# A transformer block with six feed-back layers: a new order on all engines, with the feed-forward part one turn later

## The edit

The feed-forward part, the output projection ahead of it included, now runs in the turn after the next (lag 2), and so does the loop's last turn. GpSimd's list starts in another place of the turn, so its lags are one higher for the same time. The upper part of x is written by one ScalarE copy for a pair instead of one for an item, and the lower part is made by one GpSimd subtraction for a pair instead of two on VectorE. The two reciprocals of an item's halves become one, behind both row sums. Every engine has a new list, and the banks a new table; the squares go alternately to two buffers in the order in which they are made. The operations and their sizes are the same otherwise. The diff is cut: the wait values that follow from the new lists, the rows of the bank table and the rest of ScalarE's list are left out.

```diff
@@ -20,8 +20,8 @@
 UP_TILES = [[(GATE, 0), (GATE, 1)], [(GATE, 2), (VALUE, 2)], [(VALUE, 0), (VALUE, 1)]]
 RAW_SLOTS = 4
 PAIRS, LAYER_PAIRS = N // 2, NB // 2
-LAST = 1
-SPLIT_LAG = 0
+LAST = 2
+HIGH_LAG, LOW_LAG = 0, 1
 START = 16
 GB = 4
 CROSS_HEADS = 16
...
         add_done, qk_ready, P_ready = sems("add_done", 4), sems("qk_ready", 4), sems("P_ready", 2)
         ss_ready, W_split = sem("ss_ready"), sem("W_split")
-        POOL_SEMS = add_done + qk_ready + P_ready + [ss_ready, W_split]
-
-        x_read = (v_full[0], v_full[0])
+        POOL_SEMS = add_done + qk_ready + P_ready + [ss_ready, W_split, xs_split]
@@ -200,14 +200,32 @@
                  "up": lambda k: [[gelu_done], [hh_ready], [hh_ready]][k],
                  "down": lambda k: [h_ready]}
         BANK_USERS = [
-            [("turn_p", 1, 1, 1), ("values", 0, 1, 1), ("turn_qk", 1, 0, 0), ("turn_qk", 3, 0, 0), ("scores", 0, 1, 0)],
-            [("chunk", 2, 1, 0), ("up", 2, 0, 1), ("values", 1, 0, 0)],
-            [("values", 0, 0, 1), ("turn_p", 0, 1, 1), ("v", 1, 0, 0), ("scores", 0, 0, 0), ("turn_qk", 0, 1, 0), ("turn_p", 1, 0, 0)],
-            [("chunk", 0, 0, 0), ("chunk", 0, 1, 0), ("turn_qk", 2, 0, 0), ("turn_qk", 1, 1, 0)],
-            [("chunk", 1, 0, 0), ("chunk", 1, 1, 0), ("turn_qk", 0, 0, 0), ("scores", 1, 0, 0), ("v", 0, 1, 0)],
-            [("chunk", 3, 0, 0), ("xc", 0, 0, 1), ("up", 0, 0, 1), ("turn_qk", 3, 1, 0), ("turn_qk", 2, 1, 0), ("turn_p", 0, 0, 0)],
-            [("values", 1, 1, 1), ("Wo", 0, 0, 1), ("v", 0, 0, 0), ("v", 1, 1, 0), ("scores", 1, 1, 0)],
-            [("chunk", 2, 0, 0), ("chunk", 3, 1, 0), ("up", 1, 0, 1), ("down", 0, 0, 1)]]
+            [("turn_qk", 2, 0, 1), ("chunk", 1, 0, 0), ("scores", 0, 1, 1), ("values", 0, 0, 1), ("turn_p", 0, 1, 1), ("turn_qk", 1, 0, 0)],
+            [("turn_qk", 0, 0, 1), ("turn_qk", 0, 1, 1), ("turn_qk", 2, 1, 1), ("chunk", 3, 0, 0), ("chunk", 0, 1, 0)],
+            [("turn_qk", 3, 0, 1), ("up", 1, 0, 2), ("v", 1, 0, 0), ("v", 0, 1, 0)],
+            [("Wo", 0, 0, 2), ("scores", 1, 1, 1), ("v", 0, 0, 0), ("turn_p", 1, 1, 1), ("values", 0, 1, 1)],
+            [("scores", 1, 0, 1), ("chunk", 2, 1, 0)],
+            [("xc", 0, 0, 2), ("turn_qk", 3, 1, 1), ("up", 0, 0, 2), ("turn_p", 1, 0, 1), ("values", 1, 0, 1), ("chunk", 3, 1, 0)],
+            [("scores", 0, 0, 1), ("turn_p", 0, 0, 1), ("chunk", 1, 1, 0), ("v", 1, 1, 0)],
+            [("chunk", 0, 0, 0), ("turn_qk", 1, 1, 1), ("chunk", 2, 0, 0), ("up", 2, 0, 2), ("down", 0, 0, 2), ("values", 1, 1, 1)]]
+
...
+
+        def squares_before(c, r):
+
+            at = square_place(c, r)
+            turns, place = divmod(at - 2, len(SQUARE_TURNS))
+            before, of, lag = SQUARE_TURNS[place]
+            return before, of, SQUARE_TURNS[at][2] - lag + turns
+
+        def square_out(c, r):
+            return sq[:, square_place(c, r) % 2]
 
         def bank_place(kind, k, r):
             return next((b, users, place) for b, users in enumerate(BANK_USERS) for place, user in enumerate(users)
@@ -371,6 +386,12 @@
 
             def step(it, on, splitting):
 
+                def x_rest(lag):
+                    pair = it - lag
+                    pool.wait_ge(xsh_ready, n_(pair) + 1)
+                    pool.sem_inc(wait_met, 1)
+                    nc.gpsimd.tensor_tensor(xsl[:], shifted_pair(pair), xsh[:], ALU.subtract).then_inc(xs_split, 1)
+
                 def add(c, lag, r):
                     n = (it - lag) * 2 + r
                     pool.wait_ge(rot_done[c], n_(n) + 1)
...
                     n = (it - lag) * 2 + r
-                    pool.wait_ge(rs_done[e], n_(n) + 1)
+                    pool.wait_ge(rs_done, n_(n) + 1)
                     nc.gpsimd.tensor_tensor(P[:, r, e], P[:, r, e], spread(rs[:, r, e], 8, DH),
                                             ALU.mult).then_inc(P_ready[e], 1)
 
                 def split_low():
-                    pair = it - SPLIT_LAG
+                    pair = it - LOW_LAG
                     lower_part(pair + LAYER_PAIRS, pair % LAYER_PAIRS)
 
+                if on(2):
+                    normalise(3, 2, 0)
+                    bound_norms(2, 1)
+                if on(1):
+                    x_rest(1)
+                if on(2):
+                    normalise(0, 2, 0)
+                    add(0, 2, 1)
+                    normalise(1, 2, 1)
+                    add(3, 2, 1)
+                    normalise(0, 2, 1)
+                    normalise(3, 2, 1)
+                    add(2, 2, 1)
+                    normalise(2, 2, 1)
+                if on(1):
+                    add(0, 1, 0)
+                if on(2):
+                    divide(0, 2, 0)
+                    divide(1, 2, 0)
                 if splitting:
                     split_low()
                 if on(1):
-                    divide(1, 1, 1)
-                    divide(0, 1, 1)
-                if on(0):
-                    add(1, 0, 0)
-                    add(0, 0, 0)
-                    bound_norms(0, 0)
-                    add(3, 0, 0)
-                    normalise(1, 0, 0)
-                    add(2, 0, 0)
-                    normalise(0, 0, 0)
-                    normalise(3, 0, 0)
-                    normalise(2, 0, 0)
-                    add(1, 0, 1)
-                    bound_norms(0, 1)
-                    add(0, 0, 1)
-                    add(3, 0, 1)
-                    normalise(1, 0, 1)
-                    normalise(3, 0, 1)
-                    add(2, 0, 1)
-                    normalise(2, 0, 1)
-                    normalise(0, 0, 1)
-                    divide(1, 0, 0)
-                    divide(0, 0, 0)
+                    add(1, 1, 0)
+                    add(2, 1, 0)
+                if on(2):
+                    divide(1, 2, 1)
+                    divide(0, 2, 1)
+                if on(1):
+                    bound_norms(1, 0)
+                    add(3, 1, 0)
+                    normalise(1, 1, 0)
+                    normalise(2, 1, 0)
+                    add(1, 1, 1)
 
             pool.wait_ge(in_ready, 16 * N_INPUTS)
             pool.sem_inc(c_ctx, START)
...
             def step(it, on, splitting):
 
-                def x_parts(lag, r):
-                    n = (it - lag) * 2 + r
-                    act.wait_ge(h_ready, n_(it - lag) + 1)
-                    act.wait_ge(x_read[r], n_(n) - 1)
-                    nc.scalar.copy(xsh[:, r], shifted_x(it - lag, r)).then_inc(xsh_ready, 1)
+                def x_parts(lag):
+                    pair = it - lag
+                    act.wait_ge(h_ready, n_(pair) + 1)
+                    act.wait_ge(x_read[0], n_(pair * 2) - 1)
+                    act.wait_ge(x_read[1], n_(pair * 2))
+                    act.sem_inc(wait_met, 1)
+                    nc.scalar.copy(xsh[:], shifted_pair(pair)).then_inc(xsh_ready, 1)
 
@@ -619,66 +650,72 @@
                     act.wait_ge(w1_loaded, pair // LAYER_PAIRS * 32 + START)
                     upper_part(pair + LAYER_PAIRS, pair % LAYER_PAIRS)
 
-                if on(0):
-                    x_parts(0, 0)
-                    x_parts(0, 1)
-                if on(1):
-                    v_out(0, 1, 1)
+                if on(2):
+                    p_out(0, 2, 1)
+                if on(1):
+                    square(2, 1, 1)
+                    norms(1, 0)
+                    square(0, 1, 1)
+                    v_out(1, 1, 0)
+                    square(3, 1, 1)
+                if on(2):
+                    o_out(1, 2, 1)
+                    o_out(0, 2, 1)
+                if on(1):
+                    v_out(1, 1, 1)
+                if on(0):
+                    x_parts(0)
+                if on(1):
+                    keys(0, 1, 0)
+                    norms(1, 1)
                 if splitting:
                     split_high()
                 if on(1):
+                    v_out(0, 1, 1)
+                if on(0):
+                    square(0, 0, 0)
+                if on(1):
+                    queries(1, 1, 0)
+                if on(2):
+                    deviations(2)
+                if on(1):
+                    queries(0, 1, 0)
+                if on(0):
+                    square(1, 0, 0)
...
@@ -752,16 +789,11 @@
 
             def step(it, on, splitting):
 
-                def x_rest(lag, r):
-                    n = (it - lag) * 2 + r
-                    dve.wait_ge(xsh_ready, n_(n) + 1)
-                    nc.vector.tensor_tensor(xsl[:, r], shifted_x(it - lag, r), xsh[:, r], ALU.subtract).then_inc(xs_split, 1)
-
                 def squares(c, lag, r):
@@ -800,8 +832,13 @@
                     dve.wait_ge(exp_done[e], n_(n) + 1)
                     dve.wait_ge(P_ready[e], n_(n) - 1)
                     nc.vector.tensor_reduce(psum[:, r, e], P[:, r, e], AX, ALU.add).then_inc(sum_done[e], 1)
-                    dve.wait_ge(sum_done[e], n_(n) + 1)
```

(260 more changed lines are left out.)

87 lines of the change are left out of this document (14 added, 73 removed).

## What the kernel has to compute

```python
x = x + tanh(g_xattn) * cross_attention(layernorm(x), ctx)
y = layernorm(x)
for i in range(6):
    t = shift_tokens(y)                     # the upper 64 features come from the token before
    q, k, v = split(t @ Wqkv[i], 3)         # 16 heads of 64
    q, k = l2norm(q) * q_scale[i], l2norm(k) * k_scale[i]
    q, k = rotary(q), rotary(k)             # a straight product and one with swapped halves, added
    # windows of 32 tokens, each sees itself and the window before
    o = softmax(mask(q @ k.T * 8)) @ v
    y = o @ Wo[i] + y
    xn = layernorm(shift_tokens(y)) * ln_g[i] + ln_b[i]
    a, gate = split(xn @ W1[i] + b1[i], 2)
    y = a * gelu(gate) @ W2[i] + b2[i] + y
out = x + tanh(g_ffn) * y
```

## Baseline

| | before |
|---|---|
| time, median of 3 runs | 1667.87 us (1664.49 to 1669.25) |
| span of the profiled execution | 1664.0 us |
| TensorE busy | 1529.5 us (92%) |
| VectorE busy | 1370.9 us (82%) |
| ScalarE busy | 1205.7 us (72%) |
| GpSimd busy | 1155.7 us (69%) |
| mean granted TensorE clock | 0.981 |

### One profiled run, no edit

One profiled execution on the slowest core, in us unless ns is written; L12 is line 12 of the kernel. 1 busy time (PEld: TensorE's weight loads), 2 busy tenths in 40 slices (PEclk: granted clock), 3 DMA queues, 4 the chain that ended last, 5 costly groups with the idle time before them and its releaser, 6 DMA issues.

```text
span 1664.0 us, 79947 instructions
## 1 busy us (share of the span) xinstructions
PE 1529.5 (92%) x31136; PEld 1250.3 (75%) x31136; DVE 1370.9 (82%) x2593; ACT 1205.7 (72%) x2381; POOL 1155.7 (69%) x1118
## 2 busy tenths in 40 slices
PE   4579899999999999999999999999999999999996
PEld 2467777777777777877777777777777777777775
DVE  3578788888888888888888888888888888888883
ACT  3457777777777777777778777777777877777772
POOL 1276677777777777777677777777767766776770
PEclk8689999999999999999999999999999999999998
DMA  4101110111011011110111101112110001000001
GB/s 138 46 27 31 31 40 25 34 58 40 25 34 40 25 47 56 30 34 25 40 37 55 40 25 34 34 30 62 30 34 19 29 29 54 28 23 25 19 28 36
DMA packets 41455, 62.31 MB, mean 37 GB/s; under 512 B 3662, under 2 KB 30412, under 8 KB 41420
## 3 DMA queue, kind: packets, MB, share of 16 engines
q1 hardware_dynamic: 41420, 61.84, 12.6%
HBM read 18.84 MB, written 1.05 MB: 12 GB/s over the span
## 4 chain that ended last, share of the span: by engine, by line
PE 77%; ACT 10%; issue 6%; DVE 4%; POOL 1%; DMA 1%; DVEq 1%; SPq 1%; ACTq 0%; POOLq 0%
PE bank L1056 12%; PE bank L984 11%; PE bank L1068 10%; PE bank L1027 8%; PE bank L977 7%; PE bank L979 6%; PE bank L978 6%; PE bank L1103 4%; PE bank L1092 3%; ACT qT L542 3%; ACT v L556 3%; PE bank L1093 2%; PE bank L1094 2%; PE bank L1076 2%; ACT xfh L598 1%
## 5 line engine op out<-in xcount | busy, mean ns | idle before, releaser
L378 POOL TENSOR_TENSOR u<-u,t 128x512 f32<-128x512 f32 x384 | 489.3, 1280 | 194.9 <-DVE u L771 108.2
L392 POOL TENSOR_TENSOR u<-u,rn 128x512 f32<-128x512 f32 x384 | 392.4, 1042 | 7.9 <-ACT rn L536 1.1
L398 POOL TENSOR_TENSOR P<-P,rs 128x512 f32<-128x512 f32 x192 | 198.5, 1055 | 121.0 <-DVE rs L804 121.0
L977 PE MATMUL bank<-Wl,xsh 128*128 (+1 forms) x576 | 273.9, 476 | 5.7 <-DVE xsl L758 2.4
L771 DVE TENSOR_TENSOR u<-bank,TC 128x512 f32<-128x512 f32 x384 | 257.9, 681 | 1.5
L764 DVE TENSOR_REDUCE ss<-sq 128x8 f32<-128x512 f32 x384 | 244.5, 678 | 17.3 <-ACT sq L525 16.4
L780 DVE TENSOR_TENSOR t<-bank,TS 128x512 f32<-128x512 f32 x384 | 249.4, 680 | 2.2 <-issue 1.4
L525 ACT ACTIVATE sq<-bank 128x512 f32<-128x512 f32 x384 | 213.0, 595 | 31.8 <-DVE ss L764 20.5
L979 PE MATMUL bank<-Wh,xsh 128*128 (+1 forms) x576 | 229.5, 398 | 0.0
L978 PE MATMUL bank<-Wh,xsl 128*128 (+1 forms) x576 | 229.3, 398 | 0.0
L984 PE MATMUL bank<-shape_constants,u 128*128 128x128 f32 x1536 | 208.0, 273 | 5.7 <-POOL u L392 5.5
(11 more groups left out here) (102 smaller groups left out, 2949.6 us busy)
## 6 DMA issues: line engine op xcount, KB each, us to landing
vs<-v SPq DMA_DIRECT2D x96, 384.0 KB, 3.3
Wraw<-in_L_ffn_Wqkv_dram SPq DMA_DIRECT2D x72, 117.5 KB, 2.1
WoS<-in_L_ffn_Wo_dram SPq DMA_DIRECT2D x6, 512.0 KB, 3.7
W1h<-Wh SPq DMA_DIRECT2D x6, 341.0 KB, 2.5
W1l<-Wl SPq DMA_DIRECT2D x6, 341.0 KB, 2.9
Wraw<-in_L_ffn_W_dram SPq DMA_DIRECT2D x12, 116.0 KB, 2.1
OT<-in_x_dram SPq DMA_DIRECT2D x2, 512.0 KB, 5.6
v<-in_ctx_dram SPq DMA_DIRECT2D x2, 512.0 KB, 6.9
```

The source lines that it names most:

```text
L378: nc.gpsimd.tensor_tensor(u[:, r, c], u[:, r, c], t2[:, r, c % 2], ALU.add).then_inc(add_done[c], 1)
L392: nc.gpsimd.tensor_tensor(by_head(u[:, r, c]), by_head(u[:, r, c]), spread(rn[:, r, HC * c:HC * c + HC], HC, DH), ALU.mult).then_inc(qk_re ...
L977: nc.tensor.matmul(out, x[0], Wl[:, w], start=True, stop=False)
```

## On the chip

Change in run time: -3.3%.

| | before | after |
|---|---|---|
| time, median | 1667.36 us (1664.49 to 1669.25) | 1612.03 us (1607.42 to 1612.9) |
| span of the profiled execution | 1664.0 us | 1611.0 us |
| steady turn, one output projection to the next | 32.07 us | 30.90 us |
| first projection starts at | 121.4 us | 124.5 us |
| from the last projection's start to the end | 29.6 us | 30.7 us |

The ratio of the times is 0.9667, with a 95% interval of 0.9644 to 0.9689: 55 us less. The steady turn is here the mean over eight turns from 700 us on, taken at the start of the output projection; single turns alternate by some 0.1 us, and the mean is good to about 0.01 us.

What follows compares the result with a forecast made beforehand. The prediction took TensorE to bound the kernel where the change acts. From 1667.9 us it took 70 us for shorter turns and added 15 us for the deeper pipeline, giving 1613 us, range 1575 to 1655 us.

Steps and rivals of the forecast that it cites:

- TensorE bounds the kernel: Between 700 and 1000 us TensorE is busy for 287.5 of 300 us; scaled to a turn, 1.3 us idle.
- What counts is the order: With the feed-forward part a turn later, other products stand between each of its steps in TensorE's work.
- The output projection covers the making of the new x: TensorE's output projection runs while the new x is made; no separate size given.
- The lag of one more turn: Feed-forward part a turn later, so other products stand between its steps; no separate size given.
- 1.3 us less on VectorE: 2 x 0.44 us of lower x and 2 x 0.20 us of reciprocals leave VectorE each turn, off the path.
- 0.65 us for GpSimd's subtraction: GpSimd's one added subtraction of 256 columns, estimated from 1.21 us for its subtraction of the weight parts.
- GpSimd was to stay below 26 us a turn: GpSimd's work with the added subtraction was to stay below 26 us a turn.
- 1.5 us less a turn, 70 us in all: Steady turns: 1.3 us of TensorE idle time and a little overlap saved, over some 47 turns.
- 15 us more for the deeper pipeline: Partly filled turns at both ends cost half a turn, estimated from the turn of 32 us.
- The way to the slower side: VectorE or GpSimd late with residual, new x or P; TensorE waits 1 us more a turn; slower's chance 0.12.

## Looking back

### Why the prediction was right

The main cause of the 55 us is TensorE's order: while the normalisation of the feed-forward part goes through ScalarE and VectorE, TensorE now has matmuls enough to do. Moving one half of a score computation ahead of the up products, in TensorE's old list and nowhere else, shortened the turn from 32.07 to 31.56 us and the time by 24 us, from 1665.92 us in the runs of the kernel before on the same chip to 1641.59 us. Moving the up products ahead of one product and one turn of q, in the new list and nowhere else, lengthened the turn from 30.90 to 31.73 us and the time from 1612.03 to 1647.56 us.

Point by point:

- TensorE bounds the kernel, and the gain can only be its waits. This held. TensorE's idle time fell from 1.34 to 0.44 us a turn, by 0.9 us, and the turn by 1.17 us. Idle time is a loose measure here, because the records of matmuls overlap: with the feed-forward part a turn later and the scores moved, both in the old order, TensorE had the same 0.44 us of idle time a turn and a turn of 31.44 us. It does the same matmuls in all these kernels, so the rest must lie inside what the rows count as busy; by the records the projection, for one, hands over to the next work 0.2 us sooner.
- What counts is the order, since other products stand between the feed-forward steps. This held, by the two runs that moved calls of TensorE, for a good part of the gain. It was not a matter of how busy the others are: with about 87 us in 300 us taken from GpSimd and 43 us from VectorE the old order still needed 32.01 us a turn.
- The output projection covers the making of the new x. This held: in the kernel after the projection runs from 778.53 to 782.14 us, the upper part of x is copied from 778.96 to 779.37 us and the lower part made from 779.69 to 780.33 us. The kernel before showed no wait of TensorE for it either, so this kept a cost away and brought none of the gain.
- The lag of one more turn was named with the order as one thing. Alone it does next to nothing: in the old lists it freed the centring product, the wait at the up products grew by 0.3 us, the turn was 32.01 us instead of 32.07 us, and the kernel took 1675.36 us. Of these 0.3 us some 0.2 us came from the lower half of the normalised x, which took 694 instead of 484 ns (median) beside an addition of GpSimd; the prediction had no such cost. With the moved scores on top the turn was 31.44 us and the time 1644.85 us. Whether the new lists need the lag as a whole was not tried.
- 1.3 us less on VectorE is off the path. This held, and the size was too large. With the subtractions and the reciprocals put back on VectorE in the new lists the turn was 30.93 us against 30.90 us, and the kernel took 1607.65 us against 1612.03 us, with overlapping intervals of the ratios. In the old lists these same parts made the kernel slower, 1709.81 us, since P waited for the joined reciprocal and x for GpSimd. The durations of VectorE's instructions, added up, fell by 28.5 us, 0.6 us for each of 48 pairs: the reciprocals saved 0.3 instead of 0.4 us, the lower half of the normalised x grew by 0.7 us where it now meets GpSimd, and small differences elsewhere made up 0.1 us. Its busy time, which counts overlap once, fell by 41.8 us.
- 0.65 us for GpSimd's subtraction, from one of 470 columns: measured 0.68 us. GpSimd was to stay below 26 us a turn, and it works for 24.5 us.
- 1.5 us less a turn, 70 us in all: this term was too large. The turn lost 1.17 us, 55 us over 47 turns.
- 15 us more for the deeper pipeline: this term was too large as well. Span less 47 steady turns went from 156.7 to 158.7 us, 2 us more: the first projection starts 3.1 us later and the stretch from the last projection to the end is 1.1 us longer, but the last turn, with little work left in it, takes 28.1 us against 31.4 us. Where the old lists got the deeper pipeline it cost 8.9 us (165.6 against 156.7 us), so the new lists and not the depth alone set it.
- The way to the slower side, 1 us more of waiting in each turn: its terms add up to 1730 us, not to the 1725 us that were given. It did not come about in the new lists, and it was a fair price for such a miss: the small parts of the change in the old lists cost 0.9 us a turn.

So the sum of 1613 us lies 1 us from the measured 1612.03 us because two terms were off by 15 and 13 us and cancelled: the closeness is luck. The mechanism was right as far as it was tested; the sizes of both terms were not.

What stays open: of the 1.17 us, 0.51 us were had by the moved scores and 0.12 us by the lag on top. The last 0.54 us lie in the rest of the new order. The distances between the starts of TensorE's matmuls show where the old order with both edits still loses, over the usual distances: 0.5 us around the last turn of q or k and the second item's scores, and 0.3 us ahead of the second item's values. In the new order each of these is under 0.1 us, but it has 0.4 us ahead of a product of q and k and 0.3 us ahead of a mask product. No run took these one by one. With about half of the other engines' additions, scalings, squares and swapped products left out the new order came to 30.21 us a turn, so 0.7 us that hangs on the work of the other engines is left in it.

### What to carry to other kernels

When one engine is over 90% busy and still idles a little, look at each of its waits for the path that leads to it, and compare the length of that path with the engine's own work listed between its two ends; moving one independent piece of work into that stretch can be worth more than taking work off the other engines. A gain found at one wait is kept only if the next wait is not close behind, so read the turn after the edit and not the wait. A deeper software pipeline pays only through an order that uses it, and its price at the ends should be estimated from how full the first and last turns are, not as a fixed share of a turn. When a wait grows after a move, look first whether the instruction that it waits for got slower: its new place can lie beside another engine's work.

### What the runs showed of the hardware

- Some instructions of VectorE get slower beside GpSimd, and others don't. The lower half of the normalised x, with two large inputs in SBUF, took 484 ns (median) in the kernel before, where it ran between two operations of GpSimd, and 1212 ns in the kernel after, with 485 to 1594 ns over 48 of them. In the timeline it starts at 789.61 us, inside an addition of GpSimd that runs from 789.19 to 790.46 us, and ends at 790.75 us:

```profile
789.19 1.27 POOL L399 TENSOR_TENSOR u<-u,t 128x512 f32<-128x512 f32 x1
```

- How long it takes is set by the end of GpSimd's instruction. In the kernel after it starts inside one in 46 of 48 cases, 0.40 to 1.11 us ahead of that one's end, and it always ends 0.28 us behind it (279 to 287 ns). With the feed-forward part a turn later in the old order it was the same: 46 of 48 cases, 0.32 to 0.60 us ahead, and 279 to 286 ns behind. So however long it had stood beside GpSimd, it still needed 0.28 of its 0.48 us after that. The subtractions of x, of half as many columns, end 0.15 us behind GpSimd when they are back on VectorE (146 to 154 ns in 93 of 96 cases).
- When the subtractions of x went back to VectorE in the new lists, they took 979 ns of 128 columns against 442 ns before, and the lower half of the normalised x was back at 478 ns: the same instruction, with another place in time. The reads that have one input in PSUM kept their time (0.68 us for the rotary products) in all kernels. The Trainium skill, "SBUF — State Buffer", section "Who interferes with whom", says that a VectorE instruction with two SBUF inputs contends with a GpSimd instruction that reads SBUF, and that one with at most one SBUF input, outside its two-port modes, doesn't. The traces agree with both halves. The same page, section "SBUF: two separate sides", says that whichever of the two starts first keeps the shared ports for its whole instruction and the other is fully blocked. The fixed 0.28 us behind GpSimd's end agrees with a block that lasts until then. It is less than the 0.48 us of the instruction alone, so some 0.2 us of its recorded time passed beside GpSimd; what runs in them, no trace shows, and spans on GpSimd are rough.
- A path of small dependent operations kept its length when the engines on it got lighter: centring to up took 5.6 us in the kernel before and again 5.6 us with the halved element work.
